# Two multiplies of each scan state move from GpSimd to VectorE

### Which function is being tuned?

```python
dt = softplus(dt + dt_proj_b)                  # [4, 512 channels, 512 steps]
A = -exp(A_log)                                # [512 channels, 16 states]
def step(state, inp):                          # one time step
    d, b, c, u = inp
    dA = exp(d[..., None] * A)
    state = state * dA + (d * u)[..., None] * b[:, None, :]
    y = einsum('bdn,bn->bd', state, c)
    return state, y
```

### What was edited?

VectorE makes the whole of the first multiply as one 128x2048 instruction, and the second multiply behind the state's last scan, ahead of the adding of the state before. GpSimd keeps the adding of the bias row to `xtok` (now at the start of the batch), the making of `dtu`, and the powers of the layer norms.

```diff
-                    dbu_ready.inc(dve.tensor_tensor(hbuf[:, n % 2, POOL:], dtu[:, POOL:], bc[:, n % 4, 0:1, :].to_broadcast([P, FT - POOL, S]), ALU.mult))
+                    dbu_ready.inc(dve.tensor_tensor(hbuf[:, n % 2], dtu[:], bc[:, n % 4, 0:1, :].to_broadcast([P, FT, S]), ALU.mult))
+
+                def weigh_state(n):
+                    scanned.wait(dve, b, FT * (n + 1))
+                    hc_ready.inc(dve.tensor_tensor(hbuf[:, n % 2], hbuf[:, n % 2], bc[:, n % 4, 1:2, :].to_broadcast([P, FT, S]), ALU.mult))
...
-                    elif e == 0:
-                        pool_dbu.wait(dve, b, n + 1)
...
                             scan(n, 0)
                             scan(n, 1)
+                            weigh_state(n)
                             if n >= 1:
                                 add_y(n - 1)
...
-                    pool_dbu.inc(pool.tensor_tensor(hbuf[:, n % 2, 0:POOL], dtu[:, 0:POOL], bc[:, n % 4, 0:1, :].to_broadcast([P, POOL, S]), ALU.mult))
-
-                make_dbu(0)
-                for n in range(NS):
-                    if n == RESID:
-                        xtok_in.wait(pool, b, 16)
-                        resid.inc(pool.tensor_tensor(xtok[:], xtok[:], bo_row[:, :].rearrange("p (o f) -> p o f", o=1).to_broadcast([P, ST, F]), ALU.add))
-                    scanned.wait(pool, b, FT * (n + 1))
-                    hc_ready.inc(pool.tensor_tensor(hbuf[:, n % 2], hbuf[:, n % 2], bc[:, n % 4, 1:2, :].to_broadcast([P, FT, S]), ALU.mult))
-                    if n + 1 < NS:
-                        make_dbu(n + 1)
+                xtok_in.wait(pool, b, 16)
+                resid.inc(pool.tensor_tensor(xtok[:], xtok[:], bo_row[:, :].rearrange("p (o f) -> p o f", o=1).to_broadcast([P, ST, F]), ALU.add))
+                scanned.wait(pool, b, FT * NS)
```

More of the change, by code:

```diff
@@ L109, in attention_and_scan @@
     CONV, SILU, XP = 6, 14, 16
-    RESID = NS - 2
     assert NH == 8 and not tasks.keys() & ahead.keys()
@@ L202, in attention_and_scan @@
         dbu_ready = sig("dbu_ready", NS)
-        pool_dbu = sig("pool_dbu", NS)
         scanned = sig("scanned", NS * FT)
@@ L588, in _ @@
             y_added.prime(dve)
+            hc_ready.prime(dve)
             dve.wait_ge(weights_in["scan"].sem, weights_in["scan"].n)
@@ L748, in _ @@
         def _(pool):
-            hc_ready.prime(pool)
             pads_ready.inc(pool.memset(mhalf[:], -0.5))
```

### Where does the old version spend its time?

The page is one execution under the profiler, slowest core; times in us unless marked ns, Lnnn a source line. Parts: engine busy times, 40 slices in busy tenths (PEclk is TensorE's granted clock), DMA queues, the critical chain, the costliest instruction groups (busy, mean ns, idle before and its releaser), DMA issues. The chain is left out here.

```text
span 2794.3 us, 24739 instructions
## 1 busy us (share of the span) xinstructions
PE 2099.7 (75%) x7084; PEld 1094.0 (39%) x7085; DVE 1756.5 (63%) x2388; ACT 999.3 (36%) x2162; POOL 931.5 (33%) x378
## 2 busy tenths in 40 slices
PE   5566656656665556446999999999999985699990
PEld 2222222222222222223555455455545545466650
DVE  4999989998999899963544455345435433211116
ACT  4344334443344444322434245334424433111110
POOL 1566545662566366622110211121022103111105
PEclk8777867767776767667999999999999995799995
DMA  4111031102111111006000100000000008511215
GB/s 152 33 31 47 0 91 27 48 9 76 30 38 31 45 49 34 23 4 218 1 1 1 47 1 1 17 30 1 1 30 1 1 15 296 184 64 64 68 53 188
DMA packets 76665, 143.05 MB, mean 51 GB/s; under 512 B 7920, under 2 KB 18288, under 8 KB 76544
## 3 DMA queue, kind: packets, MB, share of 16 engines
q1 hardware_dynamic: 66560, 114.40, 12.5%
q0 software_dynamic: 5760, 18.88, 2.3%
q10 hardware_dynamic: 4224, 8.39, 0.8%
HBM read 114.12 MB, written 27.53 MB: 51 GB/s over the span
## 5 line engine op out<-in xcount | busy, mean ns | idle before, releaser
L773 POOL TENSOR_TENSOR p_hbuf<-p_hbuf,p_bc 128x2048 f32<-128x2048 f32 x64 | 406.4, 6350 | 390.9 <-DVE p_hbuf L668 390.9
L668 DVE TENSOR_TENSOR_SCAN p_hbuf<-p_decay,p_hbuf 128x512 f32<-128x512 f32 x256 | 437.6, 1749 | 7.4 <-ACT p_decay L532 3.6
L1252 DVE TENSOR_REDUCE p_nmax<-p_ps_s 128x1 f32<-128x128 f32 (+3 forms) x256 | 125.1, 489 | 388.7 <-PE p_ps_s L1060 388.3
L1311 POOL TENSOR_TENSOR p_roped<-p_part,p_cross 128x512 f32<-128x512 f32 x80 | 101.2, 1265 | 693.3 <-DVE p_part L1225 693.3
L378 PE MATMUL p_ps_t<-p_ident_sb,p_prob 128*128 128x128 f32 x512 | 107.6, 348 | 268.6 <-ACT p_prob L517 252.0
L659 DVE TENSOR_TENSOR p_hbuf<-p_dtu,p_bc 128x1024 f32<-128x1024 f32 x64 | 294.4, 4601 | 3.5 <-POOL p_dtu L756 3.5
L368 PE MATMUL p_ps_s<-p_kT,p_qT 64*128 64x512 f32 x256 | 180.4, 797 | 149.7 <-ACT p_prob L512 149.7
L1160 ACT ACTIVATE p_probT<-p_ps_t 128x512 f32<-128x512 f32 (+3 forms) x256 | 113.1, 442 | 391.1 <-PE p_ps_t L1068 390.5
L1033 PE MATMUL p_pp<-p_o_w,p_aT 128*128 128x512 f32 x512 | 231.3, 598 | 3.0 <-ACT p_aT L1166 3.0
L995 PE MATMUL p_pp<-p_q_w,p_hT 128*128 128x512 f32 x512 | 232.3, 600 | 0.7 <-ACT p_kT L1116 0.7
L378 PEld LDWEIGHTS p_ps_t<-p_ident_sb,p_prob 128*128 128x128 f32 x512 | 71.5, 174 | 384.3 <-issue 304.5
(11 more groups left out here) (214 smaller groups left out, 3697.7 us busy)
## 6 DMA issues: line engine op xcount, KB each, us to landing
p_bc<-bc_rows SPq DMA_DIRECT2D x64, 512.0 KB, 4.8
expert_rows<-p_hbuf SPq DMA_DIRECT2D x40, 256.0 KB, 2.0
p_wg_sb<-in_wgT SPq DMA_DIRECT2D x8, 704.0 KB, 10.7
p_wu_sb<-in_wuT SPq DMA_DIRECT2D x8, 704.0 KB, 10.5
p_xT_sb<-in_xT SPq DMA_DIRECT2D x4, 1024.0 KB, 5.4
p_xtok<-in_x SPq DMA_DIRECT2D x4, 1024.0 KB, 5.4
x<-p_xtok ACTq DMA_DIRECT2D x4, 1024.0 KB, 5.8
p_hn<-x SPq DMA_DIRECT2D x4, 1024.0 KB, 7.8
```

Of the source, the lines that this page charges most:

```text
L668: scanned.inc(dve.tensor_tensor_scan(hbuf[:, n % 2, e, :], decay[:, n % 2, e, :], hbuf[:, n % 2, e, :], 0.0, ALU.mult, ALU.add))
L773: hc_ready.inc(pool.tensor_tensor(hbuf[:, n % 2], hbuf[:, n % 2], bc[:, n % 4, 1:2, :].to_broadcast([P, FT, S]), ALU.mult))
```

### What were the times without the change?

| what | value |
|---|---|
| time, median of 3 runs | 2790.28 us (2788.9 to 2796.51) |
| span of the profiled execution | 2794.3 us |
| its own busy time: TensorE, VectorE | 2099.7 us (75%), 1756.5 us (63%) |
| its own busy time: ScalarE, GpSimd | 999.3 us (36%), 931.5 us (33%) |

### What did the forecast say?

VectorE was taken to bound the kernel until about 1190 us. From 2790, less 148 net for scans and multiplies, 20 for normalising and 3 for last weighings, plus 10 for TensorE, came about 2630; forecast 2625 us, range 2595 to 2670.

### What happened to the run time?

New time over old: 0.9512, so faster.

The changed kernel takes 2656.81 us (median of 4 runs, 2652.81 to 2660.1) against 2790.98 us for the kernel before beside it: a ratio of 0.9512, 95% interval 0.9495 to 0.9528, some 134 us less. The profiled execution spans 2658.0 us, against 2794.3.

The account below looks back on a forecast made before the run.

Parts of the forecast that it names:

- VectorE sets the pace: First phase, until about 1190 us: VectorE, busy 1059 of 1100 us, sets the pace, so its gains shorten the span.
- The long rows are waits behind GpSimd: Scans and first multiplies: SBUF-operand work of VectorE and GpSimd shuts each other out; VectorE's instructions end 1.1 or 2.2 us after GpSimd's.
- the removed terms: VectorE's first phase: scans 143 us less, first multiplies 150 less though doubled in work, normalising perhaps 20 less.
- The normalising multiplies: VectorE's 32 normalising multiplies: average 1163 ns against 0.49 us undisturbed, so perhaps 20 us more gained.
- the wait for a batch's last weighing: End of each batch: the wait for GpSimd's last weighing shrinks, a few microseconds in all, 3 in the sum.
- The allowance of 10 us for TensorE: First phase: TensorE's 658 busy us must fit into some 920; projection slots may make VectorE wait, 10 us allowed.
- The rival, a broadcast operand that is dear by itself: First multiply: a half's 4.6 us is its own price; 13.8 us more a state, about 3520 us; slower, chance 0.04.

### Why was the prediction right, but 32 us too low?

The main cause of the gain: VectorE, which sets the pace of the first phase, no longer waits for GpSimd's multiplies, and that time was worth more than the work it took over. Three idle multiplies a state, put on GpSimd in the changed kernel with nothing waiting for their results, brought the time from 2656.8 to 3005.5 us, with 343 us of it in the lengthened scans, first multiplies and additions of y. Fills in their place, which read nothing, left it at 2654.2.

- **VectorE sets the pace, so that what it gains shortens the span: right.** The rows of its scans, its multiplies, its additions of y and its normalising became 140.1 us shorter in sum (-134.5 -137.3 +146.7 +1.2 -16.2), and the kernel 134.2 us.
- **The long rows are waits behind GpSimd, ended by its end: right.** With the first multiply alone moved, it took 6.00 us while GpSimd weighed and ended 2.15 us after it; undisturbed it takes 2.28. The Trainium skill, page SBUF — State Buffer, section Who interferes with whom, says that the ports which the two engines share are an exclusive lock, and that the engine which comes later is blocked for the other's whole instruction, not slowed. These traces agree in both directions: VectorE's multiply took 6.00 us behind the weighing, and a 64x4 multiply of GpSimd's 2.22 us behind VectorE's. For VectorE instructions with two SBUF inputs the same section sets apart a GpSimd instruction that only writes SBUF, and the run with fills agrees: the addition of y kept its 2.28 us.
- **The sum: the removed terms were sized too large.** Forecast as removed were 143 us from the scans, 150 from the first multiply and 20 from the normalising, less 145 for the weighings. Measured were 134.5, 137.3, 16.2 and 146.7. The step that failed priced every VectorE row as undisturbed, although GpSimd keeps its 128x2048 adding of the bias row, once a batch, among the scans. It still stretches one multiply to about 6.0 us, or one pair of scans to 6.59, in each batch. With the adding left out the kernel took 2638.0 us, 18.8 us less. That is the largest part of the 32 us missed; the rest is spread over undisturbed prices some hundredths too low (scans 298.9 us in that run, forecast 294), the normalising, and the 4 us by which the forecast, 2625, lay under its own sum, 2629.
- **The normalising multiplies and the wait for a batch's last weighing: one wait, counted twice.** The prediction read 1163 ns as the mean of all 32 normalising multiplies; it is that of 12 in one stretch, and over all 32 the mean is 993. Only the last of each batch is long, 4.54 us instead of 0.49, because it stands behind GpSimd's last weighing. These four make the 16.2 us. The adding of y that needs this weighing then starts without idle time, so the further 3 us of the sum were part of the 16.2. In the kernel before (VectorE, then GpSimd):

```profile
318.35 4.54 DVE L652 TENSOR_SCALAR p_prob<-p_prob,p_rinv 128x512 f32<-128x512 f32 x1
322.82 0.68 DVE L610 TENSOR_TENSOR p_v<-p_pp,p_bv_row 128x512 f32<-128x512 f32 x1
323.42 2.27 DVE L677 TENSOR_TENSOR p_yacc<-p_yacc,p_hbuf 128x2048 f32<-128x2048 f32 x1
...
316.12 6.49 POOL L773 TENSOR_TENSOR p_hbuf<-p_hbuf,p_bc 128x2048 f32<-128x2048 f32 x1 [5.10 <-DVE p_hbuf L668]
```

- **The allowance of 10 us for TensorE, as it must do its work in less time: the size was near, the cause is not shown.** VectorE's time not busy in the stretch of the scans went from 41 us (1100 - 1059) to 46.6 (963 - 916.4). But its waits that the trace puts down to TensorE in the first phase are the same before and after, 21.0, 5.0 and 2.7 us. What grew are a wait for ScalarE (23.3 to 26.5) and time ahead of row maxima for which the trace names no releaser (8.7 to 11.5).
- **The rival, a broadcast operand that is dear by itself: it fell.** It gave 4.6 us for a half multiply and 9.2 for a full one; the full multiply with a broadcast operand takes 2.28 us where GpSimd is silent, and the weighing 2.29. The kernel before could have told: at the start of a batch, with GpSimd silent, its half multiply took 1.22 us.

```profile
371.64 1.22 DVE L659 TENSOR_TENSOR p_hbuf<-p_dtu,p_bc 128x1024 f32<-128x1024 f32 x1
```

- **Both parts of the move matter.** With the first multiply alone moved the kernel took 2734.4 us, with the weighing alone 2694.1, with both 2656.8. GpSimd's share of the first multiply was no help: VectorE's half took 2.77 us in the mean with GpSimd's half beside it, and the whole takes 2.45.

### What carries over to other kernels?

A row's duration can hold a wait: where an instruction takes longer than a larger one of the same kind, look at what the other engine does at its start, and whether it ends a fixed time after that engine's instruction. GpSimd's two-operand work on SBUF beside a busy VectorE is no second pair of hands: price it by the time that VectorE stands still, here 3.7 us (6.00 less 2.28) for a weighing that VectorE makes in 2.29. And when such work is moved, look for what is left of it on GpSimd, and keep that out of the forecast gain.

### What did the runs show of the hardware that was not expected?

- GpSimd's 64x1024 multiply costs about as much as its 128x1024 one: in the run with idle multiplies it held the addition of y for about 2.2 us (4.43 us against 2.28). The 128x1024 half multiply of the kernel before ended 2.2 us after VectorE's own multiply, which held it up (3.32 us from its start, 1.1 of them behind VectorE); where nothing held it, it took 2.34.
- A 64x1024 fill on GpSimd takes 0.95 us and passes beside VectorE's two-operand instructions, yet it held a normalising multiply, which has one large operand, for 0.6 us (1.10 instead of 0.49). A 64x4 multiply, which reads operands, waited till the end of VectorE's weighing, 2.22 us in all against 0.20 for the shortest.
- An instruction that waits in this way counts as busy: VectorE showed 96% before and 95% after, with 361 us of its scan and first-multiply rows before being longer than an undisturbed pair of scans (2.33 us) and half of an undisturbed full multiply (2.28 us) would make them: 437.6 - 128 x 2.33 + 294.4 - 64 x 1.14.
